# A two-layer window-attention kernel: the order of work on every engine set by new tick tables

## The edit

New values in the tables.

The set of instructions, their buffers and their waits stay as they are. SCORES goes from -58 to -59, every entry of USES, WORK, ONCE and SETUP may change, and MOVES grows from 9 to 25 entries. CLOCK stays. Since the turn of the three PSUM banks follows the order of USES, the partner that a step waits for changes with it.

```diff
-        SCORES = -58
+        SCORES = -59
         AV = 17
         USES = (
-            {"et0": 4, "o1": 62, "k0": -73, "k2": -50, "qk0": -109, "dn": 105, "k1": -60, "v01": -87, "mx": 90,
-             "et1": 30, "x": -119, "h0": 97, "o0": 57, "q0": -64, "ve": -79, "on": 68, "h1": 99, "es0": -36,
-             "qk1": -107, "es1": -29, "q1": -55, "pr": 77, "h2": 99, "q2": -48, "m": -7},
-            {"qk1": -121, "g0": -106, "qk0": -124, "g1": -106, "q3": -62, "et0": 10, "q5": -54, "g2": -104,
-             "k2": -49, "v01": -88, "m": -7, "q4": -48, "q2": -65, "on": 71, "es0": -32, "k0": -69, "h1": 100,
-             "q1": -70, "qf": -115, "q0": -77, "pr": 76, "es1": -27, "x": -129, "dn": 104, "h0": 97, "o1": 64,
-             "k1": -62, "mx": 89, "o0": 61, "g3": -99, "h2": 100, "et1": 12, "ve": -83},
+            {"pr": 77, "es0": -34, "k2": -50, "h0": 99, "on": 70, "q0": -68, "q2": -48, "h1": 100, "o0": 61,
+             "h2": 101, "q1": -57, "qk1": -104, "x": -120, "mx": 91, "m": -9, "o1": 64, "k0": -72, "et0": 1,
+             "k1": -63, "v01": -88, "es1": -26, "qk0": -107, "et1": 22, "ve": -83, "dn": 105},
+            {"k0": -69, "h2": 99, "k2": -48, "es1": -30, "q3": -63, "v01": -89, "et0": 11, "h0": 96,
+             "g2": -103, "g3": -102, "o1": 62, "dn": 104, "q0": -74, "q2": -66, "h1": 97, "q1": -71, "x": -127,
+             "qk0": -119, "qk1": -118, "es0": -31, "k1": -62, "ve": -85, "g0": -109, "on": 69, "q5": -50,
+             "o0": 61, "q4": -42, "et1": 12, "m": -9, "mx": 88, "g1": -105, "qf": -113, "pr": 74},
         )
         WORK = (
-            {"stats": -144, "inv_std": -140, "xn": -140, "xe": -134, "cosine": -96, "sine": -97, "rotate": -90,
-             "hi0": -86, "hi1": -83, "lo0": -85, "lo1": -81, "out0": 27, "out1": 43, "out2": 52, "xb": 46,
-             "hk0": -80, "hk1": -83, "lk0": -79, "lk1": -82, "mstats": 78, "minv": 78, "mxn": 88, "mxb": 88,
-             "gelu0": 97, "gelu1": 99, "gelu2": 99},
-            {"stats": -146, "inv_std": -146, "xn": -137, "sh0": -101, "sh1": -99, "sh2": -95, "sh3": -95,
-             "bounds": -92, "qrel": -82, "hi0": -89, "hi1": -82, "lo0": -76, "lo1": -70, "rexp": -79,
-             "sums": -73, "ew0": 13, "ew1": 19, "out0": 20, "out1": 32, "out2": 54, "xb": 72, "hk0": -91,
-             "hk1": -95, "lk0": -90, "lk1": -92, "vk": -66, "mstats": 77, "minv": 80, "mxn": 82, "mxb": 84,
-             "gelu0": 98, "gelu1": 99, "gelu2": 99},
+            {"stats": -153, "inv_std": -141, "xn": -139, "xe": -125, "cosine": -91, "sine": -101,
+             "rotate": -87, "hi0": -81, "hi1": -84, "lo0": -68, "lo1": -78, "out0": 27, "out1": 32, "out2": 52,
+             "xb": 40, "hk0": -80, "hk1": -82, "lk0": -68, "lk1": -70, "mstats": 78, "minv": 78, "mxn": 78,
+             "mxb": 79, "gelu0": 98, "gelu1": 98, "gelu2": 98},
+            {"stats": -150, "inv_std": -149, "xn": -149, "sh0": -101, "sh1": -98, "sh2": -94, "sh3": -90,
+             "bounds": -89, "qrel": -89, "hi0": -84, "hi1": -90, "lo0": -71, "lo1": -79, "rexp": -77,
+             "sums": -73, "ew0": 11, "ew1": 25, "out0": 21, "out1": 42, "out2": 53, "xb": 67, "hk0": -95,
+             "hk1": -92, "lk0": -73, "lk1": -73, "vk": -44, "mstats": 75, "minv": 75, "mxn": 78, "mxb": 103,
+             "gelu0": 96, "gelu1": 97, "gelu2": 98},
         )
-        ONCE = {"f0": 4, "wa": 99, "wb": 102, "f1": 134, "bk": 145}
-        SETUP = {"pads": -113, "bv0": -103, "values0": -92, "keys": -73, "scales0": 7, "fc00": 15, "fc01": 28,
-                 "scales1": 32, "lnb1": 91, "fc10": 100, "fc11": 131, "bare": 132, "values1": 149, "qkv1": 149,
-                 "clear": 152, "pads1": 163}
-        MOVES = {("prepare", 0): 1, ("attend", 15): -2, ("mlp", 2): 4, ("mlp", 14): 5, ("mlp", 1): 1,
-                 ("prepare", 1): -2, ("attend", 8): -1, ("mlp", 15): 2, ("prepare", 3): -1}
+        ONCE = {"f0": -9, "wa": 117, "wb": 117, "f1": 143, "bk": 179}
+        SETUP = {"pads": -118, "bv0": -112, "values0": -88, "keys": -51, "scales0": -6, "fc00": 12, "fc01": 40,
+                 "scales1": 50, "lnb1": 104, "fc10": 107, "fc11": 118, "bare": 142, "values1": 155,
+                 "qkv1": 158, "clear": 181, "pads1": 193}
+        MOVES = {("mlp", 14): 18, ("mlp", 1): 7, ("attend", 14): -5, ("mlp", 2): 4, ("mlp", 3): 4,
+                 ("prepare", 4): -5, ("mlp", 13): 5, ("mlp", 0): 4, ("attend", 15): -1, ("attend", 2): -1,
+                 ("prepare", 7): 2, ("attend", 3): -1, ("prepare", 15): -1, ("attend", 0): 2, ("attend", 6): 1,
+                 ("mlp", 12): 9, ("attend", 7): 1, ("prepare", 3): -1, ("mlp", 15): -2, ("prepare", 2): -4,
+                 ("attend", 13): -1, ("mlp", 6): 1, ("mlp", 7): 1, ("prepare", 6): 1, ("prepare", 1): -1}
```

## The computation

```python
h = layer_norm(x); h, pad = window_partition(h, 14)
q, k, v = split(h @ w_qkv + b_qkv)
q, k = apply_rot_embed_cat(q, rope), apply_rot_embed_cat(k, rope)   # layer 0 only
a = (q * hd**-0.5) @ k.T                                            # layer 1: + rel_h + rel_w of q
x = x + gamma_1 * window_unpartition(softmax(a) @ v @ w_proj + b_proj)
x = x + gamma_2 * (gelu(layer_norm(x) @ w_fc1 + b_fc1) @ w_fc2 + b_fc2)   # layer 1: both gammas are 1
```

## The kernel as it stood

| what | us |
|---|---|
| median of 3 runs | 572.3 (570.03 to 575.05) |
| the profiled execution, its own time | 571.97 |
| its span, first to last instruction | 569.8 |
| TensorE (PE) busy in the span | 521.0 |
| VectorE (DVE) busy | 386.6 |
| ScalarE (ACT) busy | 367.7 |
| GpSimd (POOL) busy | 226.7 |
| mean granted TensorE clock | 0.962 of full speed |

### Its profile

The page is one execution under the profiler, slowest core; times in us unless marked ns, Lnnn a source line. Parts: engine busy times, 40 slices in busy tenths (PEclk is TensorE's granted clock), DMA queues, the critical chain, the costliest instruction groups (busy, mean ns, idle before and its releaser), DMA issues.

```text
span 569.8 us, 13552 instructions
## 1 busy us (share of the span) xinstructions
PE 521.0 (91%) x4832; PEld 467.3 (82%) x4832; DVE 386.6 (68%) x915; ACT 367.7 (65%) x778; POOL 226.7 (40%) x324
## 2 busy tenths in 40 slices
PE   8767979999899999999999999999999999979875
PEld 7756868799798988888979898888889898868664
DVE  3887699968987758866758678776858677351230
ACT  0442347653959485969687886969688787755501
POOL 8233427625418353334536253343627234030210
PEclk9896699998999999999999999999999999988899
DMA  7410005000000000000000000000000000000000
GB/s 193 115 41 1 3 2 148 2 1 2 3 1 3 2 2 2 3 2 2 2 3 2 12 22 24 4 1 16 4 3 15 1 17 3 16 3 24 6 14 14
DMA packets 11055, 10.44 MB, mean 18 GB/s; under 512 B 3664, under 2 KB 9456, under 8 KB 10992
## 3 DMA queue, kind: packets, MB, share of 16 engines
q1 hardware_dynamic: 9264, 6.79, 4.5%
q10 hardware_dynamic: 1728, 2.81, 1.7%
HBM read 7.75 MB, written 1.57 MB: 16 GB/s over the span
## 4 chain that ended last, share of the span: by engine, by line
PE 57%; issue 17%; DVE 10%; POOL 7%; ACT 5%; DMA 2%; ACTq 0%; DVEq 0%; POOLq 0%
PE ps L1121 15%; PE ps L1324 9%; PE ps L1179 7%; PE ps L1193 5%; PE ps L1246 4%; PE ps L1269 4%; PE ps L1301 3%; DMA QT<-mT 2%; PE ps L1163 2%; PE ps L1219 1%; DVE mneg L713 1%; PE ps L1281 1%; PE ps L1208 1%; POOL QT L1041 1%; POOL xnm L353 1%
## 5 line engine op out<-in xcount | busy, mean ns | idle before, releaser
L882 ACT ACTIVATE PT<-ps 98x392 f32<-98x392 f32 x192 | 94.4, 496 | 52.7 <-PE ps L1246 51.6
L713 DVE TENSOR_REDUCE mneg<-ps 98x2 f32<-98x392 f32 x192 | 106.6, 560 | 32.1 <-PE ps L1193 29.9
L1246 PE MATMUL ps<-QT,KM 128*98 128x196 f32 x384 | 80.7, 293 | 3.1 <-DMA QT<-mT 2.4
L1193 PE MATMUL ps<-KM,QT 128*98 128x196 f32 x384 | 78.2, 286 | 3.6 <-DVE mneg L713 3.2
L1121 PE MATMUL ps<-WQ,XHa 128*128 128x384 f32 (+2 forms) x320 | 64.3, 305 | 5.4 <-DVE XHa L610 3.2
L1324 PE MATMUL ps<-W,GT 128*128 128x192 f32 x384 | 65.8, 328 | 2.6 <-ACT GT L924 2.5
L1121 PE MATMUL ps<-XHm,WF 128*128 128x256 f32 x384 | 64.6, 288 | 1.1 <-DVE XHm L610 1.0
L964 POOL TENSOR_SCALAR vepsm<-mvm 128x2 f32<-128x2 f32 x16 | 3.1, 193 | 155.8 <-DVE mvm L589 155.8
L1324 PEld LDWEIGHTS ps<-W,GT 128*128 128x128 f32 x384 | 62.0, 190 | 3.6 <-ACT GT L924 3.6
L812 ACT ACTIVATE KM<-ps 64x512 fp32r<-64x512 f32 x80 | 47.4, 592 | 24.7 <-PE ps L1179 24.2
L1193 PEld LDWEIGHTS ps<-KM,QT 128*98 128x98 f32 x384 | 52.2, 169 | 11.4 <-issue 4.0
(11 more groups left out here) (162 smaller groups left out, 1149.8 us busy)
## 6 DMA issues: line engine op xcount, KB each, us to landing
X<-in_x SPq DMA_DIRECT2D x8, 94.5 KB
out<-X SPq DMA_DIRECT2D x8, 94.5 KB
W<-in_w ACTq DMA_DIRECT2D x1, 576.0 KB, 5.6
W<-in_w SPq DMA_DIRECT2D x1, 576.0 KB, 3.9
raw<-in_w ACTq DMA_DIRECT2D x1, 384.0 KB, 3.5
raw<-in_w ACTq DMA_DIRECT2D x2, 192.0 KB, 4.2
raw<-in_w SPq DMA_DIRECT2D x1, 384.0 KB, 4.2
raw<-in_w SPq DMA_DIRECT2D x2, 192.0 KB, 4.8
```

Source lines behind the costliest of these rows:

```text
L713: v.tensor_reduce(mneg[n % 2][0:CH, 0:2 * NH].rearrange("p (t h) -> p t h", t=2)[:, :, h], bank[0:CH, 0:2 * NM].rearrange("p (t k) -> p t ...
L882: a.activation(PT[:, at % (2 * GROUP), :], ps[0:CH, ST_BANK + h % 2, 0:2 * NM], ACT.Exp)\
L1193: last = mm(ps[0:CH, S_BANK + h % 2, NM * t:NM * t + NM], QT[p][:, h, CH * t:CH * t + CH], KM[p][:, h, 0:NM], start=True, stop=True)
L1246: last = mm(ps[0:CH, ST_BANK + h % 2, NM * c:NM * c + NM], KM[p][:, h, CH * c:CH * c + CH], QT[p][:, h, 0:NM], start=True, stop=True)
```

## Measured

The edit saved 3.7% of the run time.

The changed kernel takes 551.55 us (median of 4 runs, 549.91 to 552.95) against 573.45 for the kernel before, measured beside it (4 runs, 570.03 to 575.05): the ratio is 0.9625, 95% interval 0.957 to 0.968. The sign held, and so did the gelu term. The gain was more than twice what I had summed: half of it lies in the tail, where I had put 4.8 us, and most of the rest in the middle, where I had put nothing.

The account below looks back on a forecast made before the run. The prediction took VectorE to bound the head and TensorE, 97% full, the middle. Head 4.0, gelu 1.85, down projections 1.6 and last image 3.2, less 1.6, gave 9.05 us won: 571.97 to 563.0 us, range 553 to 572.

Parts of the forecast that it names:

- the gelu term: Middle, about 154 us: slot 1's three gelu become adjacent on ScalarE, so TensorE's wait for GT goes; 1.85 us won.
- the one in the middle: Rest of the middle: nothing won from old waits; new waits cost 0.1 us for each of 16 slots, 1.6 us lost.
- "3.2" for the last image: Tail: mx.14 behind AV2.15 and dn.14 behind pr.15 shorten the last image; 3.2 us won, bounds 0 and 5.4.
- "Won: 1.6 us" for the down projections of slots 12 to 14: Tail: other TensorE work between h2 and dn covers the waits for gelu; 1.6 us won, bounds 0 and 1.6.
- (a): Head, first keys: earlier cosine on VectorE shortens TensorE's wait before k0.0; 1.1 us won, bounds 0 and 1.65.
- (b): Head, k0.1: stats.2 and x.2 placed earlier shorten its wait for GpSimd; 1.0 us won, bounds -1 and 2.3.
- (c): Head: f0 ahead of S1.1 and m.0 cuts VectorE's wait for it; 1.9 us won, bounds -5.3 and 5.9.
- rival 4: Head wins nothing: the chain m.0, row, T0.0 is the bound and f0 in it takes gains back; 567.0 us, chance 0.09.
- T0.0 later than 60.28: Head, sign of being wrong: T0.0 starts later than 60.28 us with VectorE idle behind it.
- Rival 1: Middle gives back what the ends win, 0.6 us a slot lost in place of 0.1; 571.0 us, chance 0.15.
- rival 2: Head is won whole, some 10 of VectorE's 11.25 idle us; 557 us, or 553 with the clock; chance 0.14.
- Rival 3: Layer 1: GpSimd's new queue makes q0 late by 2.35 us in each of 8 images; 582 us, chance 0.08.

Follow-up runs that it names:

- e4: The kernel before with SCORES at -59 in place of -58 and nothing else changed: 574.25 us, ratio 1.002.
- e8: The changed kernel with SCORES back at -58: 559.22 us, ratio 0.978.
- e5: The kernel before with layer 1's row bounds (qrel) written two ticks later on VectorE, behind the split of the next image's input: 582.49 us, ratio 1.0169.
- e6: The changed kernel with the MLP of slot 14 moved by 5 ticks again, not 18: 554.8 us, ratio 0.9691.
- e10: The changed kernel without the moves of the MLPs of slots 12 and 13 (9 and 5 ticks): 560.76 us, ratio 0.9792.
- e13: The changed kernel with the setup piece values0 behind the rotation of slot 0 (-84 in place of -88): 551.71 us, ratio 0.9618.
- e7: The changed kernel with f0, the small products of fc1's folded bias, back at tick 4 in place of -9: 553.05 us, ratio 0.9659.
- e1: The kernel before with the two tables of layer 1 and the place of the scores from the changed kernel: 566.94 us, ratio 0.9906.
- e2: The kernel before with layer 0's tables, one-time and setup pieces, scores' place and moves of slots 0 to 7 from the changed kernel: 578.23 us, ratio 1.0104.

## Afterwards

### Why the prediction was wrong in size

By stage, first the gain that I forecast, then the gain in the trace (the 1.85 us at slot 4 stands by itself):

| stage | forecast | trace |
|---|---|---|
| head, to the first score of slot 4 | 4.0 | -0.45 |
| the wait for gelu, slot 4 to 5 | 1.85 | 1.8 |
| all other slots to slot 15 | -1.6 | 8.7 |
| tail, slot 15 to the end | 4.8 | 10.5 |

**The step that failed** is the one in the middle: "For the rest of the middle I take 0 for each image from the old waits", with bounds of -0.9 and +1.15 us an image and +0.1 taken. Layer 1 won 1.3 us an image, outside my bounds. The bound rested on "the middle is 97% full": I took busy time for work. Four images before, from slot 10 to 14, and four after (windows):

```profile
322.70:451.90 129.20, 124.79 (x1208) 112.57 (x1207) 93.54 (x224) 103.01 (x225) 57.09 (x77) 1.00 0.04 10
```

```profile
319.00:443.00 124.00, 122.70 (x1207) 111.81 (x1205) 92.15 (x224) 101.34 (x226) 67.52 (x78) 1.00 0.04 10
```

For the same 1207 products TensorE is busy 2.1 us less (0.5 an image) and idle for 1.3 in place of 4.4 us (0.8 an image). So two fifths of what was won lay inside the busy time. Single rows show how. In the old trace a score is followed by a stack, first without a wait, then with one:

```profile
319.52 0.43 PE L1193 MATMUL ps<-KM,QT 128*98 128x196 f32 x2
319.79 0.60 PE L1179 MATMUL ps<-ident,QS 128*128 128x128 f32 x4
...
344.14 0.42 PE L1193 MATMUL ps<-KM,QT 128*98 128x196 f32 x2
345.24 0.63 PE L1179 MATMUL ps<-ident,QS 128*128 128x128 f32 x4 [0.67 <-DVE XHa L610]
```

The starts are 0.27 us apart without a wait and 1.10 with it. The pause is 0.83 us and the idle time shows 0.67. That this makes up all of the 0.5 us an image is not shown.

Which wait it was, the experiments tell. The XHa wait is gone in e4, whose image is 0.74 us shorter, and in after; e8 has the new tables without e4's number, and its image is 1.10 us shorter. So the two edits win largely the same time, and together 1.3. e5 takes the wait away by another edit, which moves nothing but the cast of the bounds, so this cast is what held the split back. Before, that cast ran beside GpSimd's low halves, and took four times what it takes after and in e5. The view of that one line, in the kernels before, after and e5:

```profile
L692 DVE CAST QS<-raw x8: 696/701/791, 247.4 to 472.4; 128x36 fp32r<-128x36 f32 x8
```

```profile
L695 DVE CAST QS<-raw x8: 182/183/185, 241.4 to 456.9; 128x36 fp32r<-128x36 f32 x8
```

```profile
L692 DVE CAST QS<-raw x8: 166/173/184, 248.9 to 482.3; 128x36 fp32r<-128x36 f32 x8
```

So by estimate 0.5 us of the 0.7 that the stack waited are what the cast loses beside GpSimd (0.70 less 0.18). It isn't proved to be the whole cause: the cast was slow in all eight images before, and four of them show the wait; in e4 most of the casts are still slow (172 to 742 ns, the longer, the longer GpSimd's operation beside them still ran), and the XHa wait is gone there as well; that the maximum ahead of it comes one tick earlier is only argued. The Trainium skill, page "SBUF — State Buffer", section "Who interferes with whom", counts a cast among the instructions that can hold the pair of ports that VectorE shares with GpSimd, and says that whichever of the two comes second waits. These rows agree. I had weighed this rule in the prediction at one MEMSET. That came out for VectorE: the scaling that took 2.55 us beside it takes 0.31 to 0.32 in after, where the MEMSET starts only at 174.8 us. But the stretch from slot 4 to 5, in which it lies, won no more than the gelu term. The place where the rest of the middle shows the rule is eight casts of 36 columns.

**The tail.** "3.2" for the last image is met in number, 3.25 by e6, and part of that is luck. My sum had 16.7 us from AV2.15 to mx.15, and it took 14.8; it had 1.7 us for AV2.15 with its edge part, from a row of before at half clock. The clock there was not a term of it:

```profile
532.90:536.30 3.40, 3.40 (x32) 2.15 (x31) 0.84 (x2) 1.55 (x4) 0.75 (x2) 0.50 0.00 0
```

AV2.15 took 1.51 us in this window and takes 0.86 at full clock in after. "Won: 1.6 us" for the down projections of slots 12 to 14 was mis-sized: e10 puts the moves of the MLPs 12 and 13 at 9 us, and between the first score of slot 15 and AV2.15, where most of it lies, the changed kernel won 6.3. I had counted one wait, dn for gelu, and not that the MLP's input and gelu's copies are late in the same slots; nor the clock. Before, the granted clock was 0.51 from 509 to 516 us, after it is 1.00 there, and 0.66 only from 497 to 502.

**The head.** (a) gave 0.4 us in this pair of traces and 0.2 to 1.4 in others with the same two heads: values0 took back what the cosine won, and without it the wait is the one that the text had named at its lower bound, "GpSimd's sine is the later one" (e13). (b) came out below its bound of -1 in this pair: k0.1 is 0.9 us later though k0.0 is 0.4 earlier, so -1.3, for the reason given there: the sines of slot 1 start at 39.36 us and not at 37.04, behind VectorE's qk1.1. (c), f0, I sized at 1.9; e7 gives 1.5 within overlapping intervals: neither refuted nor shown. The head as a whole won nothing, as rival 4 said, but rival 4's reason isn't shown: in e7 the chain of the row ends 4.65 us earlier, and slot 4 starts no sooner. The wait for gelu is gone, as computed; that the stretch from slot 4 to 5 shows 1.8 us too is partly luck, since other traces of the new head have 32.6 to 34.2 us there. Of my own signs of being right, an image of about 32 us failed, and T0.0 later than 60.28, a sign of being wrong, appeared.

**The rivals.** Rival 1 (the middle gives back) didn't come about; rival 2's 553 us is near in number, by another mechanism. Rival 3 was wrong for this change, whose bounds are cast ahead of time, but e5 shows its mechanism in the old order: a stack that waits 1.5 us for GpSimd's last low half costs 2 us an image, the half clock included. I had said 2.35.

**What stays open:** why layer 0's tables and the score's place win nothing alone and 8 and 7.7 us in the set. For the tables the main places are known (between slots 4 and 5, and images 8 and 9), not which pair of entries is to blame at each; the loss of e8 is spread over all stages. What bounds the head is open as well, and so is why the clock falls behind one pause and not behind another as long.

### What to carry to other kernels

An engine at 97% busy is no proof that a new order has nothing to win: take the period between two equal pieces of work, and compare it with the sum of the steps that the same products take without a wait. Look at the granted clock behind a pause of TensorE as well, since in e5 the same pause of 1.5 us cost 1.0 to 1.5 us more, by estimate, where a stretch at half clock followed. Where a small VectorE instruction has a duration of four times its brother's, look at what GpSimd does beside it before you move it; and test a set of tables as a set, for its parts alone (e1, e2 and e4; the first two contain the third) gave -5.5, +5.8 and +1.8 us.

### What the runs showed of the hardware

- A cast of 128x36 on VectorE took 0.70 us in each of 8 images beside GpSimd's tensor operations, and 0.17 to 0.18 us while GpSimd stood still. The other side pays too: GpSimd's normalising of the attention's input (128x192) took 1.0 us in layer 1 before, and in after 1.6 to 2.5 us in 11 of 12 cases, beside VectorE's masked copies (line 670). TensorE did not wait for it there.
- Of four pauses of 1.5 us on an otherwise full TensorE in e5, three were followed by 3.4 us at a granted clock of 0.50 and one was not. In e10 pauses of 2.1 and 1.6 us were, and one of 2.6 us was not. Pauses of 0.3 to 0.7 us in the kernel before were not, from 255 to 480 us.
- TensorE's busy time isn't constant for the same work: 521.0 and 509.5 us for the same 4832 products.
